# Global attention on two 64-row parts of the array, values projected in place, maxima over two banks

### Which function is being tuned?

```python
def _L0_attn_ref(x, Wqkv, bqkv, Wo, bo):
    B, S, D = x.shape                       # 8, 512, 128
    qkv = (x @ Wqkv.T + bqkv).reshape(B, H, S, 3 * hd)   # H = 16, hd = 8
    q, k, v = jnp.split(qkv, 3, axis=-1)
    scores = jnp.einsum('bhsd,bhtd->bhst', q, k) * (1.0 / math.sqrt(hd))
    attn = jax.nn.softmax(scores, axis=-1)
    vals = jnp.einsum('bhst,bhtd->bhsd', attn, v)
    return vals.reshape(B, S, D) @ Wo.T + bo

xn = _layernorm(x)
x = x + _L0_attn_ref(xn, ...) + _L0_ffn_ref(xn, ...)
```

### Which lines change?

Only the global attention changes.

- A tile's four heads lie in two halves of the partitions: heads 0 and 1 (by place) in rows 0 to 63, heads 2 and 3 in rows 64 to 127. Every product for maxima and scores contracts over 64 rows, and comes in pairs, one on each half of the array, into the two banks of one slot. The transposes that build the operands are 64 x 64 blocks, 64 of them a tile where there were 32 of 128 x 64; their copies out of PSUM are two of 128 partitions where there were four of 64.
- DVE reduces the maxima of two banks in one instruction (8 a tile, 16 before). Minus one stands in the keys' rows, so the negation falls away (4 small instructions for 6).
- The values are projected by 16 small products of their own, straight to the partitions that they are needed in; one DVE addition writes them (16 copies of 32 x 32 before).
- Operands are held four deep, the loop is unrolled four times, tiles stay up to three steps in flight, and all five engines' orders and the table of slots are new: three slots of two banks and one of one bank, where there were three of one bank and two of two.
- POOL builds the stack with 6 instructions for 12; the shift rows go out in two DMAs for one; the table of the exponential is loaded once by hand.

```diff
-CREDIT = 2
+CREDIT = 4
...
 AT_PE_ORDER = stages(
-    "stack3- proj scores0-- max0- max1- max2- scores1-- scores2-- max3- max4- scores3-- max5- scores4-- max6- "
-    "max7- scores5-- max8- max9- pv0-- max10- max11- scores6-- max12- scores7-- max13- max14- stack0 max15- "
-    "pv1-- shift- stack1 stack2 vals-- y-- ")
+    "scores3--- scores4--- proj max0- scores5--- pv0--- shift-- max1- scores6--- max2- pv1--- scores7--- max3- "
+    "pv2--- scores0-- max4- pv3--- scores1-- stack0 max5- vals--- scores2-- max6- stack1 y--- max7- ")
 AT_DVE_ORDER = stages(
-    "bias max0- max1- max2- max3- max4- max5- max6- max7- max8- max9- max10- max11- max12- max13- max14- "
-    "max15- shift- outputs-- values result-- ")
+    "shift-- bias max0- max1- max2- max3- max4- outputs--- max5- max6- result--- max7- ")
 AT_ACT_ORDER = stages(
-    "take stack2- stack3- exp0-- exp1-- exp2-- exp3-- exp4-- exp5-- exp6-- exp7-- stack0 shift- stack1 vals-- ")
+    "take stack1- exp3--- exp4--- exp5--- shift-- exp6--- exp7--- exp0-- exp1-- stack0 vals--- exp2-- ")
 AT_POOL_ORDER = stages(
-    "parts place ")
+    "place--- parts-- ")
 AT_SP_ORDER = stages(
     "dma- ")
 AT_SLOTS_OF = (
-    "proj stack1 max2 max4 max6 max9 max11 max14 y ",
-    "stack2 max1 max3 max5 max8 max10 max13 max15 shift ",
-    "stack0 stack3 max0 max7 max12 vals ",
-    "scores0 scores2 scores4 scores7 ",
-    "scores1 scores3 scores5 scores6 ",)
-AT_FILLS = {"proj": (1, "dve"), "stack": (4, "act"), "max": (16, "dve"), "shift": (1, "act"), "scores": (8, "act"),
+    "max0 max2 scores0 scores1 scores2 max7 ",
+    "scores3 scores5 scores6 max3 stack0 max6 ",
+    "scores4 max1 scores7 max4 max5 y ",
+    "proj shift vals stack1 ",)
+AT_FILLS = {"proj": (1, "dve"), "stack": (2, "act"), "max": (8, "dve"), "shift": (1, "act"), "scores": (8, "act"),
...
-AT_EVENTS = {"x_taken": ("act", 1), "parted": ("pool", 1), "v_placed": ("dve", 1), "stacked": ("pool", 1),
-             "shift_parted": ("dve", 1), "pv_done": ("pe", 2), "o_taken": ("dve", 1), "vals_done": ("dve", 1)}
+AT_EVENTS = {"x_taken": ("act", 1), "biased": ("dve", 1), "parted": ("pool", 1), "stacked": ("pool", 1),
+             "shift_parted": ("dve", 1), "pv_done": ("pe", 4), "o_taken": ("dve", 1), "vals_done": ("dve", 1)}
...
+SINGLE = 3
+DEEP = 4
...
-        bias = sb("at_bias", [P, 3 * P])
+        bias = sb("at_bias", [P, 2 * P])
+        bias_v = sb("at_bias_v", [P, 4, HD])
...
-        qkv = sb("at_qkv", [P, 3, CH, HD])
+        qk = sb("at_qk", [P, 2, CH, HD])
...
-        qs = [sb(f"at_qs{i}", [P, HPT, CH, 32], BF16) for i in range(2)]
-        ks = [sb(f"at_ks{i}", [P, HPT, CH, 32], BF16) for i in range(2)]
-        vs = [sb(f"at_vs{i}", [P, HPT, 4, 32]) for i in range(2)]
-        rowmax = sb("at_rowmax", [P, HPT * 4])
-        mrest = sb("at_mrest", [P, HPT * 4])
-        mpart = sb("at_mpart", [P, 3, HPT * 4], BF16)
-        mT = sb("at_mT", [3 * HPT * 4, P], BF16)
-        probs = [sb(f"at_probs{i}", [P, 2, SEQ]) for i in range(2 * HPT)]
+        qs = [sb(f"at_qs{i}", [P, 2, CH, 32], BF16) for i in range(DEEP)]
+        ks = [sb(f"at_ks{i}", [P, 2, CH, 32], BF16) for i in range(DEEP)]
+        vs = [sb(f"at_vs{i}", [P, HPT, 4, 32]) for i in range(DEEP)]
+        rowmax = sb("at_rowmax", [P, 2, 8])
+        mrest = sb("at_mrest", [P, 2, 8])
+        mpart = sb("at_mpart", [P, 2, 3, 8], BF16)
+        mT = sb("at_mT", [2 * 3 * 8, P], BF16)
+        probs = [sb(f"at_probs{i}", [P, 2, SEQ]) for i in range(8)]
...
-        slots = [ctx.enter_context(nc.psum_tensor(f"at_slot{i}", [P, SEQ] if i < 3 else [P, 2, SEQ], F32)) for i in range(5)]
+        slots = [ctx.enter_context(nc.psum_tensor(f"at_slot{i}", [P, 1 if i == SINGLE else 2, SEQ], F32)) for i in range(4)]
...
+        def half(r):
+            return slice(SLOTS * r, SLOTS * (r + 1))
...
+            for s in range(DEEP):
                 step(s, s, False)
-            with eng.Fori(1, TILES // 2) as i:
-                step(2 * i, 2, True)
-                step(2 * i + 1, 3, True)
-            for s in range(TILES, TILES + 2):
+            with eng.Fori(1, TILES // DEEP) as i:
+                for s in range(DEEP):
+                    step(DEEP * i + s, DEEP + s, True)
+            for s in range(TILES, TILES + 3):
...
-                sp.dma_start(qs[par][SHIFT_ROW:SHIFT_ROW + 3, :, :, :].rearrange("p h c t -> p (h c t)")
-                             .rearrange("p (r q) -> p r q", q=P),
-                             mT[:, :]).then_inc(S["shift_rows"], 16)
+                for r in range(2):
+                    sp.dma_start(qs[par][SLOTS * r + SHIFT_ROW:SLOTS * r + SHIFT_ROW + 3, :, :, :]
+                                 .rearrange("p h c t -> p (h c t)").rearrange("p (x q) -> p x q", q=P),
+                                 mT[24 * r:24 * r + 24, :]).then_inc(S["shift_rows"], 16)
...
-                    for side, row, p in ((0, 0, 0), (0, 1, 0), (0, 2, 1), (0, 3, 0), (0, 4, 1), (0, 5, 2),
-                                         (1, 0, 0), (1, 1, 1), (1, 2, 0), (1, 3, 2), (1, 4, 1), (1, 5, 0)):
-                        last = copy(stack[:, side, :, row * HD:(row + 1) * HD], part[:, p, side, :, :])
+                    for row, n, first in ((0, 3, 0), (3, 2, 1), (5, 1, 2)):
+                        of_q = part[:, first, 0, :, None, :].broadcast_to([P, CH, n, HD])
+                        of_k = part[:, 0:n, 1, :, :].rearrange("p n c d -> p c n d")
+                        for side, src in ((0, of_q), (1, of_k)):
+                            rows = stack[:, side, :, row * HD:(row + n) * HD].rearrange("p c (n d) -> p c n d", d=HD)
+                            last = copy(rows, src)
...
-                    wait(dve, "v_placed", g - 1)
-                    nc.vector.tensor_tensor(qkv[:, :, :, :].rearrange("p a c d -> p (a c d)"), slot("proj")[:, 0:3 * P],
-                                            bias[:, :], ALU.add).then_inc(S["proj_read"], 1)
-                    wait(dve, "proj_read", g)
-                    dve.sem_inc(S["biased"], 1)
-                elif kind == "values":
-                    wait(dve, "proj_read", g)
-                    wait(dve, "pv_done", g - 2, 1)
-                    for h in range(HPT):
-                        for c4 in range(4):
-                            last = nc.vector.tensor_copy(
-                                vs[par][32 * c4:32 * c4 + 32, h, :, 0:HD],
-                                qkv[32 * h:32 * h + 32, 2, :, :].rearrange("p (b c) d -> p b c d", c=4)[:, :, c4, :])
-                    last.then_inc(S["v_placed"], 1)
+                    wait(dve, "pv_done", g - DEEP, 3)
+                    nc.vector.tensor_tensor(qk[:, :, :, :].rearrange("p a c d -> p (a c d)"), slot("proj")[:, 0, 0:2 * P],
+                                            bias[:, :], ALU.add).then_inc(S["biased"], 1)
+                    nc.vector.tensor_tensor(vs[par][:, :, :, 0:HD],
+                                            slot("proj")[:, 0, 2 * P:3 * P].rearrange("p (h b d) -> p h b d", h=HPT, b=4),
+                                            bias_v[:, None, :, :].broadcast_to([P, HPT, 4, HD]),
+                                            ALU.add).then_inc(S["proj_read"], 1)
                 elif kind == "max":
                     wait(dve, "max_filled", g, n)
                     if n == 0:
                         wait(dve, "shift_parted", g - 1)
-                    nc.vector.reduce_max(rowmax[:, n:n + 1], slot("max", n)[:, :], AX.X).then_inc(S["max_read"], 1)
+                    nc.vector.reduce_max(rowmax[:, :, n], slot("max", n)[:, :, :], AX.X).then_inc(S["max_read"], 1)
                 elif kind == "shift":
-                    wait(dve, "max_read", g, 15)
+                    wait(dve, "max_read", g, 7)
                     wait(dve, "shift_filled", g - 1)
-                    link(nc.vector.tensor_scalar(mrest[:, :], rowmax[:, :], -1.0, None, ALU.mult))
-                    link(nc.vector.tensor_copy(mpart[:, 0, :], mrest[:, :]))
-                    link(nc.vector.tensor_tensor(mrest[:, :], mrest[:, :], mpart[:, 0, :], ALU.subtract))
-                    link(nc.vector.tensor_copy(mpart[:, 1, :], mrest[:, :]))
-                    link(nc.vector.tensor_tensor(mrest[:, :], mrest[:, :], mpart[:, 1, :], ALU.subtract))
-                    nc.vector.tensor_copy(mpart[:, 2, :], mrest[:, :]).then_inc(S["shift_parted"], 1)
+                    link(nc.vector.tensor_copy(mpart[:, :, 0, :], rowmax[:, :, :]))
+                    link(nc.vector.tensor_tensor(mrest[:, :, :], rowmax[:, :, :], mpart[:, :, 0, :], ALU.subtract))
+                    link(nc.vector.tensor_copy(mpart[:, :, 1, :], mrest[:, :, :]))
+                    nc.vector.tensor_tensor(mpart[:, :, 2, :], mrest[:, :, :], mpart[:, :, 1, :],
+                                            ALU.subtract).then_inc(S["shift_parted"], 1)
...
+            nc.scalar.preload_act_table(ACT.Exp)
...
-                    side, half = n // 2, n % 2
```

(108 more changed lines are left out.)

12 lines of the change are left out of this document (6 added, 6 removed).

### What does the profiler show before the change?

How to read it: one execution, slowest core, us unless ns; L and a number is a source line. 1 busy time by engine, 2 the same in 40 slices (tenths; PEclk the granted TensorE clock), 3 DMA queues, 4 the chain that set the end, 5 groups by cost and what they waited for, 6 DMA issues and landing times. The chain is left out here.

```text
span 4117.7 us, 121951 instructions
## 1 busy us (share of the span) xinstructions
PE 3683.9 (89%) x49057; PEld 2077.1 (50%) x49312; DVE 3504.1 (85%) x4692; ACT 2524.8 (61%) x3292; POOL 1584.1 (38%) x1115
## 2 busy tenths in 40 slices
PE   5888885799998999998999989999989999899997
PEld 2333331455555555555555545555555555555553
DVE  6888885789998898988898988899979899899894
ACT  3666663465666565656666656666656666566663
POOL 3222231434343444443444434444434343344441
PEclk8999997899999999999999999999999999999998
DMA  1000001111112111112111111111121111111112
GB/s 27 1 1 1 1 1 57 41 37 25 37 25 53 36 32 30 34 29 58 27 36 27 36 53 30 33 31 32 31 58 25 37 25 37 51 32 31 32 31 57
DMA packets 60615, 131.31 MB, mean 32 GB/s; under 512 B 15748, under 2 KB 31624, under 8 KB 60168
## 3 DMA queue, kind: packets, MB, share of 16 engines
q1 hardware_dynamic: 60168, 124.11, 12.5%
HBM read 23.62 MB, written 4.19 MB: 7 GB/s over the span
## 5 line engine op out<-in xcount | busy, mean ns | idle before, releaser
L1024 PE MATMUL slot<-w_qkv,xs 128*128 (+1 forms) x2304 | 1109.8, 612 | 104.4 <-issue 75.1
L750 POOL TENSOR_TENSOR half_sq<-sq 128x1024 f32<-128x1024 f32 x192 | 501.1, 2610 | 1575.5 <-ACT sq L890 1566.1
L755 POOL TENSOR_TENSOR cosq<-cosq,sinq 128x1024 f32<-128x1024 f32 x384 | 901.8, 2365 | 364.4 <-DVE sinq L799 363.3
L1024 PEld LDWEIGHTS slot<-w_qkv,xs 128*128 128x128 f32 x2304 | 410.6, 193 | 525.2 <-issue 493.4
L890 ACT ACTIVATE sq<-slot 128x1024 f32<-128x1024 f32 x384 | 391.9, 1021 | 409.8 <-PE slot L1024 409.8
L797 DVE TENSOR_TENSOR cosq<-slot,table 128x1024 f32<-128x1024 f32 x384 | 467.4, 1217 | 190.7 <-ACT sq L890 175.5
L826 DVE TENSOR_TENSOR qk<-cosq,ry 128x1024 f32<-128x1024 f32 x384 | 474.2, 1245 | 0.6 <-ACT ry L945 0.6
L799 DVE TENSOR_TENSOR sinq<-slot,table 128x1024 f32<-128x1024 f32 x384 | 465.8, 1213 | 0.0
L978 PEld LDWEIGHTS slot<-ident,qk 128*128 128x128 f32 x3072 | 350.4, 142 | 227.7 <-issue 137.7
L978 PE MATMUL slot<-ident,qk 128*128 128x128 f32 x3072 | 396.6, 275 | 48.4 <-DVE qk L826 44.3
L373 DVE TENSOR_REDUCE at_rowmax<-at_slot 128x1 f32<-128x512 f32 x512 | 317.3, 683 | 51.4 <-PE at_slot L460 49.7
(11 more groups left out here) (124 smaller groups left out, 5514.1 us busy)
## 6 DMA issues: line engine op xcount, KB each, us to landing
vb<-va SPq DMA_DIRECT2D x720, 130.0 KB, 2.3
w_qkv<-in_w_qkv SPq DMA_DIRECT2D x21, 512.0 KB, 5.6
w_o<-in_w_o SPq DMA_DIRECT2D x6, 512.0 KB
w<-in_w SPq DMA_DIRECT2D x6, 342.0 KB
res<-in_x SPq DMA_DIRECT2D x4, 512.0 KB, 6.0
kept<-res SPq DMA_DIRECT2D x1, 2048.0 KB, 8.7
out<-fin_res SPq DMA_DIRECT2D x8, 256.0 KB, 2.5
w<-in_w SPq DMA_DIRECT2D x6, 171.0 KB
```

Source lines behind the costliest of these rows:

```text
L750: nc.gpsimd.tensor_tensor(half_sq[:, :, :], squares[:, :, 0, :], squares[:, :, 1, :], ALU.add).then_inc(S["folded"], 1)
L755: nc.gpsimd.tensor_tensor(cosq[:, side], cosq[:, side], sinq[:, side], ALU.add).then_inc(S["qk"[side] + "_added"], 1)
L1024: last = nc.tensor.matmul(slot(kind, n)[:, i, :], xs[:, n * P:(n + 1) * P], w_qkv[:, (0 if layer is None else layer) % 2, "qkv".index(kind ...
```

### How fast was the old version?

| | before |
|---|---|
| device time, median of 3 runs | 4117.26 us (4111.69 to 4122.36) |
| profiled execution, time of its own | 4119.48 us |
| its span | 4117.7 us |
| PE busy | 3683.9 us, 89% |
| DVE busy | 3504.1 us, 85% |
| ACT busy | 2524.8 us, 61% |
| POOL busy | 1584.1 us, 38% |
| mean granted TensorE clock, share of full speed | 0.974 |

### Did it help?

Faster: a run takes 5.0% less time than it did.

The changed kernel takes 3911.48 us (median, 3907.09 to 3912.42) against 4119.81 us of the kernel before in the same session: ratio 0.9495, 95% interval 0.9477 to 0.9512, 208 us less.

A forecast was written before the change was run, and what follows sets the result against it. DVE and its passing round with PE and ACT bound the stage; DVE's 12.8 us plus waiting gave 14.5 a tile, 464 us for thirty-two, 490 with filling and draining, about 150 less than 640: 3968 us, range 3915 to 4035.

The forecast's parts named there:

- DVE works for about 17 of 19.7 us, and waits little: Global attention before the change: DVE is busy for about 17 us of each 19.7 us tile, with little waiting.
- DVE's work after, 12.8 us: Global attention after the change: DVE's work comes to about 12.8 us a tile.
- I add some waiting: Sixteen fills of two banks share three slots with fixed orders; waiting added, giving 14.5 us a tile.
- filling and draining: Ends of the global attention's deeper pipeline: they take thirty-two tiles from 464 to 490 us.
- The values: DVE's copies of values in the global attention: from 2.8 to about 0.3 us a tile.
- Maxima over two banks: DVE in the global attention: eight passes at about 1.15 us each, 9.2 us a tile, only 0.7 less.
- about 12: PE's total work in the global attention after the change, about 12 us a tile.
- may halve: PE's products for maxima and scores: from about 7 to 3.5 us where the two halves run side by side.
- DVE and the passing round set the cadence: Global attention before: DVE and the passing round between it, PE and ACT set the 19.7 us a tile.
- The way to slower: 96 small transposes and projections without overlap, 64-row pairs in turn: PE some 23 us a tile, near 4225 us; slower 0.04.

### Why the forecast had the direction right and the gain too small

The measured outcome, 208 us less, has one main cause: the new orders, which keep three tiles in flight and lay each tile's serial end over other tiles' maxima and scores, ended waiting that the work removed would not have ended. The cadence below is the time from one tile to the next. The cause is shown by this: with every instruction of the change kept and only orders and slots put back to the simple manner, the kernel took 4087.6 us, a gain of 33 us where the changed kernel has 208. The 176 us between them are 5.9 us a tile (cadence 18.43 against 12.57 us), of which about 1.3 us is a lower TensorE clock and 4.6 us waiting at full clock. This is measured against one simple set of orders, and a poor one: DVE waited some 6 us a tile in it, 3.9 in the kernel before. Between kernel before and changed kernel, both at full clock, the cadence fell from 18.79 to 12.57 us, 3.8 us of it work of DVE and 2.5 waiting. The work removed alone mostly turned into waiting, and it pays only together with orders that let it. The cheaper instructions are needed as well: with each pair of products forced onto one half of the array the kernel took from 4004.6 to 4089.6 us. Which property of the new orders does it, three tiles in flight, the places of the small stages or the slots, was not told apart.

- **"DVE works for about 17 of 19.7 us, and waits little."** This reading of the kernel before failed. In 200 to 400 us it was busy for 80.4%, 15.9 us a tile, and idle for 3.9. Between 2.1 and 2.8 of that sat in a seam of over 8 us at each tile's end, from one tile's last maximum to the next tile's first, in which the small stages follow one another. A row of busy shares by stretch, or the DVE timeline with its idle brackets, would have shown it. The gain forecast from waiting was 1.0 us a tile (2.7 to 1.7); it was 3.3 (3.9 to 0.6), and 2.5 against the tiles that the kernel before ran at full clock.
- **DVE's work after, 12.8 us.** It measured 12.0: 9.5 of maxima (9.2 forecast) and 0.3 of values (0.3 forecast); the small operations were taken too large. Against the cadence this term is 0.8 us of the miss.
- **"I add some waiting": 12.8 to 14.5 us.** This is the step that put the time out of the range. The term measured 0.6 us, not 1.7. With the DVE term it makes 1.9 us a tile, 62 us in all; filling and draining were 34 us where 26 were forecast, which takes 8 back, and the earlier start, not forecast, gives 6.5: 60 us, against a miss of 59 in the gain (208 for 149).
- **The values.** Forecast to save 2.5 us of DVE; in the kernel before, that part alone took it from 4120.3 to 4052.8 us, 2.1 us a tile. It did so in part through the clock, 1.00 in place of 0.93 between 200 and 400 us: against the full-clock tiles of the kernel before the cadence fell by 1.5 us (18.79 to 17.34). The copies lay in the seam.
- **Maxima over two banks.** Forecast to save 0.7 us; they went from 9.9 to 9.5, and 0.4 us is small.
- **PE, "about 12", pairs "may halve".** The total was right: 95.4% of 12.57 us are 12.0. The halving too: one pair starts 0.22 us after the other on two halves of the array and 0.44 us on one, a cadence of 12.57 against 15.06 us; sixteen pairs at 0.22 us are the 3.5 us that were forecast. But the transposes took 1.4 us where 2.4 were forecast, and the products with the values 4.3 where 3.8 were, so the total owes something to errors that cancel. The Trainium skill, in TensorEngine Tiling (Array Packing), section Overview, gives up to twice the speed where the contraction is 64 or less; the trace agrees, with 0.22 us for 0.44.
- **"DVE and the passing round set the cadence."** After the change DVE does not do so alone: with the maxima over half of the keys DVE was busy for 67% and the cadence fell only to 12.27 us. PE, at 95%, stands right behind it.
- **The way to slower** (small products without overlap, PE at 23 us a tile) did not come: 1,024 transposes of 64 x 64 took 22.1 us in 16 tiles, 1.4 us a tile.

The clock was not in the forecast. Before, it stood at 0.93 between 200 and 400 us and at 1.00 from 435 to 623 us, with a cadence of 19.72 and of 18.79 us; after, at 1.00. Over the stage before, 19.21 us a tile, it so cost about 0.4 us a tile, 13 us in all. With the simple orders it was 0.86 to 0.88, and products that nothing reads, placed in PE's waits, won 22 to 27 us; in a stretch at full clock that kernel still needed 17.15 us a tile. So the clock is a smaller part of what the orders give, and waiting the greater.

### What carries over to other kernels?

Split the cadence of a pipelined stage into busy and idle time from a row of that stage, and look at the timeline where one tile ends and the next begins, before taking a sum of durations as the bound. Work removed from such a serial end paid even in the old orders (2.1 us a tile for the values here, part of it through the clock), while all the new instructions together won only 33 us in simple orders: cheaper instructions can turn into waiting unless the orders change with them. An order that looks shorter on one engine can cost elsewhere: moving one chain a step later won 20 us in one kernel, and in the other it lost 53 us by the ratios to the kernel before (40 between the times of two sessions), with TensorE's clock down from 0.86 to 0.77. Compare cadences at the same granted clock, also within one trace: tiles of the same kernel took 19.72 us at 0.93 and 18.79 us at 1.00.

### What did the runs show of the hardware that was not expected?

- More work made a kernel faster: ten products of 512 columns a tile that nothing reads, in TensorE's waits, took it from 4087.6 to 4061.1 us (22 us by the ratios to the kernel before in each session), with the granted clock of the stage up from 0.86 to between 0.90 and 1.00.
- The clock fell behind waits of at most 1.2 us that look harmless: with the output chain moved a step later the granted clock was 0.77 between 200 and 300 us, and right behind a wait of 1.16 us a pair of products took 0.61 us for 0.39.
- With pairs forced onto one half of the array TensorE was busy for 99.6% between 200 and 400 us, at clock 1.00, in the profiled execution of 4004.6 us, while other executions of the same kernel took up to 4089.6 us, with a granted clock over the program of 0.949 for 0.973; why they got the lower clock stays open.
